# A transformer layer on one core: another order of fills, loads, transposes and stores in the projection, and loops written out

**Trace summary.** One profiled execution on the slowest core, in us unless ns is written; L12 is line 12 of the kernel. 1 busy time (PEld: TensorE's weight loads), 2 busy tenths in 40 slices (PEclk: granted clock), 3 DMA queues, 4 the chain that ended last, 5 costly groups with the idle time before them and its releaser, 6 DMA issues. The chain is left out here.

```text
span 1273.1 us, 24701 instructions
## 1 busy us (share of the span) xinstructions
PE 1169.2 (92%) x7272; PEld 651.6 (51%) x7272; DVE 961.4 (76%) x2402; ACT 688.8 (54%) x882; POOL 174.5 (14%) x322
## 2 busy tenths in 40 slices
PE   3995999999999998999998999999999699999998
PEld 3883444444434433434443444443442378888887
DVE  6874778889889887989987888988990355555553
ACT  2341346766666674666675567666668333333322
POOL 3101221111112101112111210210211311111100
PEclk9995559999999998999999899999999789999999
DMA  2899103204103201400410320140001101111100
GB/s 81 318 296 287 31 14 79 39 2 97 39 2 82 50 7 36 97 6 13 101 25 4 75 57 6 41 91 7 6 10 34 55 34 49 49 49 49 49 16 33
DMA packets 135801, 76.98 MB, mean 60 GB/s; under 512 B 91136, under 2 KB 114688, under 8 KB 135680
## 3 DMA queue, kind: packets, MB, share of 16 engines
q1 hardware_dynamic: 135680, 75.53, 22.4%
HBM read 45.62 MB, written 29.36 MB: 59 GB/s over the span
## 5 line engine op out<-in xcount | busy, mean ns | idle before, releaser
L593 ACT ACTIVATE probs<-score_ps 128x1024 f32<-128x1024 f32 (+3 forms) x640 | 537.8, 894 | 273.6 <-PE score_ps L696 272.7
L624 DVE TENSOR_REDUCE part_max<-ring 128x1 f32<-128x512 f32 x768 | 484.4, 684 | 52.3 <-PE ring L678 47.7
L678 PE MATMUL ring<-qk_sb 48*128 48x512 f32 (+3 forms) x1280 | 411.3, 458 | 44.3 <-PEq L115 13.3
L678 PEld LDWEIGHTS ring<-qk_sb 48*128 48x128 f32 x1280 | 191.6, 196 | 336.3 <-DVE part_max L624 189.5
L716 PE MATMUL out_ps<-probs,v_sb 128*32 128x512 f32 (+3 forms) x2560 | 307.7, 554 | 0.0
L621 DVE CUSTOM_DVE_ANT_0 unread<-ring,mask 128x384 bf16<-128x384 f32 (+3 forms) x512 | 226.1, 487 | 51.2 <-PE ring L678 48.9
L696 PE MATMUL score_ps<-qk_sb 50*128 50x512 f32 (+3 forms) x1280 | 220.3, 401 | 10.9 <-issue 6.7
L552 POOL TENSOR_SCALAR_AFFINE_SELECT probs<-probs 128x256 f32<-128x256 f32 x256 | 102.5, 406 | 729.1 <-ACT probs L593 726.4
L696 PEld LDWEIGHTS score_ps<-qk_sb 50*128 50x128 f32 x1280 | 118.9, 190 | 85.6 <-ACT probs L593 50.9
L935 ACT ACTIVATE silu<-g_ps 128x512 f32<-128x512 f32 x48 | 28.6, 595 | 115.3 <-PE u_ps L1070 115.3
L716 PEld LDWEIGHTS out_ps<-probs,v_sb 128*32 128x32 f32 x2560 | 51.0, 109 | 75.9 <-issue 65.4
(11 more groups left out here) (99 smaller groups left out, 1173.9 us busy)
## 6 DMA issues: line engine op xcount, KB each, us to landing
qk_sb<-qk_scratch SPq DMA_DIRECT2D x384, 64.0 KB, 2.3
qk_scratch<-qk_sb SPq DMA_DIRECT2D x32, 512.0 KB, 5.2
xt<-in_L_attn_x SPq DMA_DIRECT2D x8, 512.0 KB, 3.7
v_scratch<-v_sb SPq DMA_DIRECT2D x8, 512.0 KB, 5.8
v_sb<-v_scratch SPq DMA_DIRECT2D x32, 128.0 KB, 3.1
ctx_scratch<-ctx_out SPq DMA_DIRECT2D x32, 128.0 KB, 2.0
ctx_now<-ctx_scratch SPq DMA_DIRECT2D x8, 512.0 KB, 3.8
xr<-in_L_attn_x SPq DMA_DIRECT2D x8, 512.0 KB, 4.7
```

The source lines that it names most:

```text
L593: act.activation(probs[:, n % PRING, :, lo:CH], score_ps[pair][:, :, lo:CH], ACT.Exp, scale=SCALE).then_inc(probs_done, 1)
L624: read = dve.tensor_reduce(to, bank[:, here], AX.X, ALU.max)
L678: mm = pe.matmul(bank[:, e * n:(e + 1) * n], ops[b].q(h, ROWS, slice(q_at, q_at + P)), ops[b].k(h, ROWS, slice(x * CH, x * CH + n)), start ...
```

**Old kernel.**

- median of 3 runs: 1278.0 us (1275.52 to 1282.4)
- profiled execution: 1274.83 us, span 1273.1 us
- mean granted clock of TensorE: 0.943
- TensorE busy: 1169.2 us (92%)
- VectorE busy: 961.4 us (76%)
- ScalarE busy: 688.8 us (54%)
- GpSimd busy: 174.5 us (14%)
- DMA, all queues: 76.98 MB

**Computes.**

```python
def layer(x, W_exp, b_exp, W_comp, b_comp, w_gate, w_up, w_down):
    n = layernorm(x)                                   # no affine part, eps 1e-5
    q, k, v = split(n @ W_exp + b_exp, 3)              # 256 -> 768, 16 heads of 16
    scores = (q @ k.T) * 16 ** -0.5, masked causally   # per head, 2048 x 2048
    x = x + (softmax(scores) @ v) @ W_comp + b_comp
    n = layernorm(x)
    h = silu(n @ (w_gate / 127).T) * (n @ (w_up / 127).T)
    return x + h @ (w_down / 127).T
```

**Change tried.** In `project`:
- x has two buffers with a semaphore each; loads run up to two chunks ahead.
- GpSimd fills and masks before the first inverse deviation; the fill of batch 0's ones (128 x 4096) moves to ScalarE, ahead of its first use of the weights.
- TensorE transposes chunk n+1 between the q/k products and the v products of chunk n, and nothing precedes the products of chunk 0 but its own transposes. ScalarE and VectorE follow that order; VectorE takes statistics of chunk n+2 before, and normalises it after, its work on chunk n.
- Operand loads of batch 0 follow the stores of chunks 2 and 4; the stores of the last chunk are issued in `attend`, behind the loads of quarters 2 and 3.

In all three blocks the hardware loops are written out as straight code, and waits that were followed by a semaphore increment (`wait_apart`, used where the count is a register) are plain waits on constants.

```diff
+LOADED_AFTER = (2, 4)
...
-def wait_apart(eng, sem, count, passed):
-
-
-    eng.wait_ge(sem, count)
-    if not isinstance(count, int):
-        eng.sem_inc(passed, 1)
...
-        xt = sbuf(nc, ctx, "xt", [P, CT, D])
+        xt = sbuf(nc, ctx, "xt", [P, 2, CT, D])
...
             def load_x(n):
-                sp.dma_start(xt[:], x[bass.ds(n * CH, CH), :].rearrange("(t p) d -> p t d", p=P)).then_inc(x_in, 16)
+                if n >= 2:
+                    sp.wait_ge(normed, (n - 1) * CT)
+                sp.dma_start(xt[:, n % 2], x[n * CH:(n + 1) * CH, :].rearrange("(t p) d -> p t d", p=P)).then_inc(x_in[n % 2], 16)
...
-            for n in range(2):
-                sp.wait_ge(normed, (n + 1) * CT)
-                load_x(n + 1)
-            with sp.Fori(0, QC // 2) as i:
-                for b in range(2):
-                    sp.wait_ge(normed, (i * 2 + (b + 3)) * CT)
-                    load_x(i * 2 + (b + 3))
-                    store(i * 2 + b, b)
-            sp.wait_ge(normed, (NCH - 1) * CT)
-            load_x(NCH - 1)
...
-            for c in range(2):
-                store(QC + c, c)
-                unit0.load(sp, qk_scratch, v_scratch, 0, c)
-            store(QC + 2, 0)
-            store(QC + 3, 1)
+            for n in range(1, 4):
+                load_x(n)
+            for n in range(NCH - 1):
+                store(n)
+                if n + 4 < NCH:
+                    load_x(n + 4)
+                if n in LOADED_AFTER:
+                    c = LOADED_AFTER.index(n)
...
+                    unit0.load(sp, qk_scratch, v_scratch, 0, c)
...
             pool.memset(consts.minus_half[:], -0.5).then_inc(exponent_set, 1)
-            pool.wait_ge(exponent_set, 1)
+            pool.memset(unit0.v[:], 0.0).then_inc(v_zero, 1)
+            pool.wait_ge(v_zero, 1)
+            pool.memset(unit0.v[:, :, :, HD:HD + 1], 1.0).then_inc(v_ones, 1)
             pool.memset(consts.mask[:], 0.0).then_inc(mask_zero, 1)
...
-            inverse_deviation(0)
-            pool.memset(unit0.qk[:, 1].bitcast(F32), 1.0).then_inc(k_ones, 1)
-            inverse_deviation(1)
-            pool.memset(unit0.v[:], 0.0).then_inc(v_zero, 1)
-            inverse_deviation(2)
...
-            with pool.Fori(0, NCH - QC) as n:
-                inverse_deviation(n + QC)
+            for n in range(NCH):
+                inverse_deviation(n)
...
+            act.wait_ge(ident_made, 1)
+            act.activation(unit0.qk[:, 1].rearrange("p x t -> p (x t)"), consts.ident[:, 0:1].to_broadcast([P, PAIRS * S]), ACT.Copy, scale=0.0, bias=1.0
+                           ).then_inc(k_ones, 1)
             act.wait_ge(w_in, 16)
             act.activation(w_hi[:], w[:], ACT.Copy).then_inc(w_hi_done, 1)
             act.wait_ge(b_in, 32)
...
+            xT_high(0)
+            for n in range(NCH):
+                qk_high(n)
+                if n + 1 < NCH:
+                    xT_high(n + 1)
...
-            norm(1)
-            with dve.Fori(0, NCH // 2 - 1) as i:
-                for b in range(2):
-                    xT_low(i * 2 + b + 1, 1 - b)
-                    norm(i * 2 + b + 2)
-                    qkv_low(i * 2 + b, b)
...
+            xT_low(0)
+            statistics(1)
+            normalise(1)
+            for n in range(NCH):
+                if n + 2 < NCH:
+                    statistics(n + 2)
+                qk_low(n)
+                if n + 1 < NCH:
+                    xT_low(n + 1)
+                v_out(n)
+                if n + 2 < NCH:
+                    normalise(n + 2)
...
-            with pe.Fori(0, NCH // 2 - 1) as i:
-                for b in range(2):
-                    turn(i * 2 + b + 1)
-                    project_chunk(i * 2 + b, b)
-            turn(NCH - 1)
-            project_chunk(NCH - 2, 0)
-            project_chunk(NCH - 1, 1)
+            for n in range(NCH):
+                project_qk(n)
+                if n + 1 < NCH:
+                    turn(n + 1)
+                project_v(n)
+
+    def store_rest(sp):
+
+        n = NCH - 1
+        for m in range(QKT):
+            sp.dma_start(qk_scratch[:, m * P:(m + 1) * P, n * CH:(n + 1) * CH].rearrange("x p t -> p x t"),
+                         qk_now[n % 2][:, :, m, :].bitcast(F32)).then_inc(qk_stored[n % 2][m], 16)
+        sp.dma_start(v_scratch[n].rearrange("(g p) f -> p g f", p=P),
+                     vs[n % 2].rearrange("p g t f -> p g (t f)")).then_inc(v_stored[n % 2], 16)
+    return store_rest
...
         def all_steps(eng, step):
 
-            step(0, 0, True, False)
-            with eng.Fori(0, UG - 1) as i:
-                step(i, 1, False, False)
-                step(i + 1, 0, False, False)
-            step(UG - 1, 1, False, True)
+            for s in range(B * UG):
+                step(s // B, s % B, s == 0, s == B * UG - 1)
...
-            for c in range(2, QC):
+            for c in range(len(LOADED_AFTER), QC):
                 ops[0].load(sp, qk_scratch, v_scratch, 0, c)
+            store_rest(sp)
...
-                if masked:
-                    wait_apart(dve, ring_full, start + 1, passed)
-                else:
-                    dve.wait_ge(ring_full, start + 1)
+                dve.wait_ge(ring_full, start + 1)
...
-            with pe.Fori(0, NCH - 1) as n:
+            for n in range(0, NCH - 1):
                 gate_up(n, 0)
```

More of the change, by code:

```diff
@@ L138, in project @@
         v_ps = banks(nc, ctx, "v_ps", VB)
-        w_in, b_in, x_in = sem("w_in"), sem("b_in"), sem("x_in")
+        w_in, b_in, x_in = sem("w_in"), sem("b_in"), [sem(f"x_in{i}") for i in range(2)]
         ident_set, ident_made, exponent_set = sem("ident_set"), sem("ident_made"), sem("exponent_set")
@@ L175, in _ @@
             sp.dma_start(bv[:], b_exp[2 * D:3 * D].rearrange("(a d) -> a d", a=1).to_broadcast([P, D])).then_inc(b_in, 16)
-            for n in range(2):
-                sp.wait_ge(normed, (n + 1) * CT)
-                load_x(n + 1)
-            with sp.Fori(0, QC // 2) as i:
-                for b in range(2):
-                    sp.wait_ge(normed, (i * 2 + (b + 3)) * CT)
-                    load_x(i * 2 + (b + 3))
-                    store(i * 2 + b, b)
-            sp.wait_ge(normed, (NCH - 1) * CT)
-            load_x(NCH - 1)
-            for b in range(2):
[L187 to L191, removed]
-            for c in range(2):
-                store(QC + c, c)
-                unit0.load(sp, qk_scratch, v_scratch, 0, c)
-            store(QC + 2, 0)
-            store(QC + 3, 1)
+            for n in range(1, 4):
[7 more added lines that the diff above has]
+                    for m in range(QKT):
+                        sp.wait_ge(qk_stored[c % 2][m], (c // 2 + 1) * 16 + FREE)
+                    sp.wait_ge(v_stored[c % 2], (c // 2 + 1) * 16 + FREE)
+                    sp.wait_ge(k_ones, 1)
+                    sp.wait_ge(v_ones, 1)
+                    unit0.load(sp, qk_scratch, v_scratch, 0, c)
         @block.gpsimd
@@ L205, in inverse_deviation @@
             def inverse_deviation(n):
-                wait_apart(pool, aggr_done, n * CT + CT, passed)
+                pool.wait_ge(aggr_done, n * CT + CT)
                 pool.tensor_scalar(var_eps[:], meanvar[:, :, 1], EPS, None, ALU.add).then_inc(eps_added, 1)
@@ L216, in _, with xT_high, qk_high @@
                                base=0, pattern=[[-1, P]], channel_multiplier=1).then_inc(mask_made, 1)
+            pool.wait_ge(v_ones, 1)
             pool.wait_ge(mask_made, 1)
-            inverse_deviation(0)
-            pool.memset(unit0.qk[:, 1].bitcast(F32), 1.0).then_inc(k_ones, 1)
-            inverse_deviation(1)
-            pool.memset(unit0.v[:], 0.0).then_inc(v_zero, 1)
-            inverse_deviation(2)
[L224 to L227, removed]
-            with pool.Fori(0, NCH - QC) as n:
-                inverse_deviation(n + QC)
+            pool.wait_ge(exponent_set, 1)
+            for n in range(NCH):
+                inverse_deviation(n)
         @block.scalar
         def _(act):
-            def xT_high(n, b):
+            def xT_high(n):
                 for k in range(KD):
                     act.wait_ge(turned, n * KD + k + 1)
-                    act.activation(xT_hi[:, b, k, :], t_ps[k][:], ACT.Copy).then_inc(xT_hi_done, 1)
-            def qk_high(n, b):
+                    act.activation(xT_hi[:, n % 2, k, :], t_ps[k][:], ACT.Copy).then_inc(xT_hi_done, 1)
+            def qk_high(n):
+                b = n % 2
                 for m in range(QKT):
                     act.wait_ge(qk_full, n * QKT + m + 1)
-                    act.wait_ge(qk_stored[b][m], (n - b) * 8 + FREE)
+                    act.wait_ge(qk_stored[b][m], n // 2 * 16 + FREE)
                     act.activation(qk_hi[b][:, m, :], qk_ps[m][:], ACT.Identity, bias=bqk[:, m:m + 1]
                                    ).then_inc(qk_hi_done, 1)
+            act.wait_ge(ident_made, 1)
```

(80 more changed lines are left out.)

23 lines of the change are left out of this document (6 added, 17 removed).

**Forecast.** TensorE was taken to set the projection's pace, with savings before and after its run. 10.6 + 11 + 6.7 - 1 = 27 us gave 1251 us; with a partly counted upside, 1249 us, range 1231 to 1261.

**Outcome.** New time over old: 0.9659, so faster.

The changed kernel takes 1236.5 us (median of 6 runs, 1234.07 to 1238.84), the kernel before beside it 1279.58 us (6 runs, 1274.22 to 1285.78). The medians are 43.1 us apart; the estimated ratio is 0.9659, 95% interval 0.9622 to 0.9696, which is 43.6 us less, 38.9 to 48.4. One execution of an experiment further down (1274.37 us) and two of the kernel before that were run beside it (1290.36 and 1291.49 us) were slow ones with a lower clock and are left out of the comparisons.

A forecast was written before the change was run, and what follows sets the result against it.

The forecast's parts named there:

- The start: Projection: chunk 1's transposes out of the way 7.7 us, fill moved off GpSimd about 3 us; 10.6 us saved.
- The gap at the block's end: After the projection: TensorE's idle 13.27 us shrinks to some 2 by earlier operand loads and later last stores; 11 us saved.
- The run through the chunks: Projection, TensorE's unbroken run of 73.8 us for eight chunks: a late load of the last x may cost 1 us.
- Writing out the loops: Attention: straight code removes two stops of 3.4 us in TensorE's stream; 6.7 us saved.
- The upside: After the gap: clock stays at 2.4 GHz, VectorE becomes the limit, another 10 to 15 us saved; four in ten.
- The danger that was named: Saturated DMA queue delays stores, buffers and the written-out code's instructions by over 30 us, for 1285 us; slower given 0.04.

The follow-up runs named there:

- an experiment further down: The changed kernel with the attention block's six middle steps again in a hardware loop, with its register waits and increments: 1252.49 us; its slowest execution took 1274.37 us.
- a kernel without increments: The changed kernel with the last chunk's five stores at the end of the projection's block again: 1243.49 us.
- the first four experiments: The changed kernel with one part undone each: attention loop put back 1252.49 us, increments put back 1244.63, operand loads later 1234.74, last stores in the block 1243.49.

**Why the prediction was right, and where its sum was short.**

The forecast was 1249 us, range 1231 to 1261, and surely faster; the kernel takes 1236.5 us. Direction and range hold, and the forecast time was 12.5 us too long. It came from added savings of 27 us (1251 us) less 2 us for an upside that did not come; the savings in the traces are 37 us, and 10 us of the difference lie in attention. Main cause: the change gains in three places of similar size, and the largest, which the forecast put lowest, is the removed hardware loop of attention. With that loop and its waits put back, all else as changed, the kernel took 1252.49 us, 16.0 more, over a third of the whole gain of 43 us (the quicker executions 14 to 16 us more, two others 28).

**The start, forecast 10.6 us earlier: right, 9.7.** The missing 0.9 us is that x itself came 1 us later. The forecast read that the first products stood behind transposes of the next chunk, and that a fill on GpSimd slowed the normalisations beside it. Both parts are shown on their own. With the transposes ahead again the first product starts at 20.10 us instead of 14.09 and the kernel takes 1245.0 us; with the fill on GpSimd again the normalisations take 4.54 us instead of 1.38 and the first product starts at 17.21 us, though of those 3 us only 1 shows in the median (1237.55). The second buffer of x, present in both, did not help the start without the new order.

**The gap at the block's end, forecast 11 us shorter: right in size, half wrong in cause.** It went from 13.27 to 1.20 us. SyncE's issuing did set the block's end: with only the last chunk's five stores back in the block the gap is 7.20 us and the kernel takes 1243.49 us. But the forecast gave a share to operand loads issued earlier, and with these put later again nothing was lost (1234.74 us, SyncE through at 90.41 instead of 89.81 us). SyncE's queue still idled ahead of stores, and took in the loads at either place. Of the other 6 us of the gap (13.27 less 7.20), 3.2 are only that TensorE's own run through the chunks was longer in that kernel (77.0 us against 73.8), and 2.9 that SyncE was through 83.6 us behind the first product instead of 86.5; what made it quicker was not isolated.

**The run through the chunks, forecast 1 us longer for a late load: 2.5 us longer, for another reason.** No wait for x shows on TensorE. One more set of transposes now lies inside the run, and its beginning is slower: the products of 512 columns follow each other every 0.43 us up to 19.8 us, that is for 5.7 us, where the kernel before did so for 2.3 us before its clock doubled. The transposes are 0.8 us, and 13 products at 0.43 us instead of 5, against 0.23 later on, 1.6 us: 2.4 of the 2.5.

**Writing out the loops, forecast 6.7 us: the step that was mis-sized.** The forecast took the two stops of TensorE at the loop's ways back, 3.4 us each, at their length. In the traces attention is 16.9 us shorter. Each way back cost 5.1 and 5.0 us, for after the 3.3 us without work the clock went to 1.2 GHz, and TensorE did 52 matmuls in the next ten us and 69 in the ten after that. In the kernel with the loop put back that stretch lasted 27 us behind one of the stops, at clocks of 0.50. Most of the other 6.8 us is spread over the steps, half a microsecond at a time. It goes with the semaphore increments behind the waits of VectorE and GpSimd: put back alone, in straight code, these lengthen the same pieces of a step by 0.3 to 0.5 us as in the kernel before, and that kernel took 1244.63 us, 8.1 more, with TensorE's waits for row maxima up from 12.2 to 17.7 us. The forecast had not counted them at all. Part of the 8.1 us can be stretches at the lower clock, of which the profiled execution had two of 17 us; one such stretch stood in the trace of a kernel without increments as well.

What holds TensorE at a way back is not settled. Nothing that the profile shows releases it. In the three us of the stop the only DMA traffic is two packets of instructions:

```profile
DMA packets 2, 0.02 MB, mean 5 GB/s; under 512 B 0, under 2 KB 0, under 8 KB 0
## 3 DMA queue, kind: packets, MB, share of 16 engines
q14 instruction: 2, 0.02, 2.1%
```

That could be code being fetched again after the jump. But three such packets also came between 380 and 390 us, where TensorE did not stop, and no run tried a shorter loop body. The Trainium skill, "Advanced Engine Details and Errata", section "ISA Cache", says that an engine holds its instructions in a few lines of 16 KB; a body of two steps, with some 1,300 matmuls and as many weight loads in it, passes through many. No run here shows that as the cause.

**The upside, forecast at four in ten: it did not come.** The idea was that a short gap would leave the clock at 2.4 GHz through the stage of row maxima. The gap is 1.20 us, and the clock still fell within the first ten us of attention and stayed at 0.50 until 174 us; from its start to the first exponentials attention took 60.0 us, 60.6 before. In that stage TensorE works in short pieces between VectorE's reductions. So the long gap was not needed for the clock to fall; what took it down is not shown.

**The profile that I started from was a quick execution.** It had 1273.1 us at a mean clock of 0.943. Other executions of the same kernel, beside the first four experiments, had spans of 1268.6 us (clock 0.947), 1271.1 (0.944), 1277.4 twice (0.936 and 0.935), 1280.8 (0.930), 1288.6 (0.924) and 1289.7 (0.921); the changed kernel's lay between 1232.4 and 1237.1 us at 0.948 to 0.953. The time of the looped kernel follows its clock, and without the loop both spread less. So the medians differ by 43 us and the two traces by 37.

**The danger that was named**, a saturated DMA queue that holds back stores and instructions, did not show: the DMA engines' share was 0.78 to 1.03 in each ten us of the projection, and TensorE ran without a break. SyncE's issues took longer there (1.31 us for the v store at 88.50 us, 0.36 for the one at 27.08 us), but TensorE shows no wait for them.

**What to carry to other kernels.**

Price a stop of TensorE by its length and by what follows: look at the granted clock and at the matmuls per ten microseconds behind it, and compare with a stretch further on. A DMA queue's issuing time matters only where it runs past the engines at the end of a block; move what stands last, and do not count a gain for moving what it can catch up on. And take the profile before with the clocks of other executions beside it, if the kernel has stops whose aftermath varies.

**What the runs showed of the hardware.**

- A hardware loop whose body is two long attention steps stopped TensorE 3.3 to 3.5 us at each way back, four times in two kernels; the same steps as straight code had no such stop.
- After such stops the clock was at 1.2 GHz for lengths that differed in the same code: 10.2, 10.2, 13.6 and 27.3 us. Straight code had dips as well, of 3.4 us about once in a step, and now and then of 17 us, with TensorE busy 97 to 100%.
- With semaphore increments behind waits, 52 per step on VectorE and 32 on GpSimd in six steps, the kernel took 8.1 us more than 1236.5, though TensorE was 97% busy in that stretch.
- The clock fell some 4 us after a gap of only 1.20 us, and stayed low for 78.5 us with TensorE busy 89 to 100% in each ten us.
